# The input's rows in DRAM: one long row per channel in place of dense blocks, in a grouped 1x1 convolution with GELU

**Profiler page.** How to read it: one execution, slowest core, us unless ns; L and a number is a source line. 1 busy time by engine, 2 the same in 40 slices (tenths; PEclk the granted TensorE clock), 3 DMA queues, 4 the chain that set the end, 5 groups by cost and what they waited for, 6 DMA issues and landing times.

```text
span 202.3 us, 1196 instructions; the slowest of 8 cores (200.5 to 202.3 us)
## 1 busy us (share of the span) xinstructions
PE 128.3 (63%) x256; PEld 39.4 (19%) x256; DVE 88.5 (44%) x128; ACT 68.3 (34%) x65; POOL 0.2 (0%) x4
## 2 busy tenths in 40 slices
PE   0759999999999999999999999999100000000000
PEld 0223223232322222222222222223000000000000
DVE  0126676666666666767676767676200000000000
ACT  0040254545454646454545555595300000000000
POOL 0000000000000000000000000000000000000000
PEclk9988999999999999999999999999955555555555
DMA  5999999999999999999999999999999999999995
GB/s 142 251 318 362 330 356 327 313 335 326 317 335 343 303 279 328 355 323 362 333 345 340 384 392 348 350 357 345 355 350 357 345 349 352 347 362 343 352 369 214
DMA packets 6918, 67.24 MB, mean 332 GB/s; under 512 B 768, under 2 KB 768, under 8 KB 1792
## 3 DMA queue, kind: packets, MB, share of 16 engines
q1 hardware_dynamic: 6048, 64.03, 94.2%
q10 hardware_dynamic: 864, 3.15, 3.8%
HBM read 33.62 MB, written 33.55 MB: 332 GB/s over the span
## 4 chain that ended last, share of the span: by engine, by line
PE 62%; DMA 5%; issue 3%; ACT 1%; DVE 0%; SPq 0%; DVEq 0%; ACTq 0%
PE products L152 58%; DMA places<-x 5%; PE parked L152 4%; ACT places L176 1%; DVE places L163 0%; SPq L129 0%; DVEq L161 0%; ACTq L174 0%
## 5 line engine op out<-in xcount | busy, mean ns | idle before, releaser
L152 PE MATMUL products<-places,weights_head 128*128 128x512 f32 x240 | 117.3, 611 | 5.2
L163 DVE TENSOR_TENSOR places<-products,places 128x512 f32<-128x512 f32 x120 | 82.9, 691 | 39.6 <-PE products L152 39.6
L176 ACT ACTIVATE places<-places 128x1024 f32<-128x1024 f32 x60 | 63.3, 1057 | 65.1 <-DVE places L163 65.1
L152 PEld LDWEIGHTS products<-places,weights_head 128*128 128x128 f32 x240 | 35.7, 188 | 86.8 <-issue 86.8
L152 PE MATMUL parked<-places,weights_head 128*128 128x512 f32 x12 | 7.3, 761 | 2.5 <-DMA places<-x 2.4
L152 PE MATMUL products<-weights_head 128*128 128x512 f32 x4 | 3.7, 1080 | 6.4 <-DMA weights_head<-wc_head 6.4
L163 DVE TENSOR_TENSOR parked<-parked,places 128x512 f32<-128x512 f32 x6 | 4.2, 699 | 5.6 <-PE parked L152 5.6
L163 DVE TENSOR_TENSOR weights_head<-products,weights_head 128x512 f32<-128x512 f32 x2 | 1.4, 691 | 9.5 <-PE products L152 9.5
L176 ACT ACT_TABLE_LOAD x1 | 1.3, 1283 | 11.0 <-DVE weights_head L163 11.0
L152 PEld LDWEIGHTS parked<-places,weights_head 128*128 128x128 f32 x12 | 2.5, 230 | 8.0 <-issue 8.0
L176 ACT ACTIVATE places<-parked 128x1024 f32<-128x1024 f32 x3 | 2.8, 1015 | 0.0
## 6 DMA issues: line engine op xcount, KB each, us to landing
places<-x SPq DMA_DIRECT2D x21, 1536.0 KB, 50.1
out<-places SPq DMA_DIRECT2D x19, 1536.0 KB, 46.4
out<-places ACTq DMA_DIRECT2D x6, 512.0 KB, 22.9
weights_head<-wc_head SPq DMA_DIRECT2D x1, 576.0 KB, 5.2
out<-weights_head SPq DMA_DIRECT2D x1, 512.0 KB, 45.5
```

Source lines behind the costliest of these rows:

```text
L152: nc.tensor.matmul(product(u, n, first), weights, cells(u, first, BANK), start=True, stop=True).then_inc(product_ready, 1)
L163: nc.vector.tensor_tensor(total, product(u, n, first), cells(u, first, BANK), ADD).then_inc(sum_ready, 1)
L176: nc.scalar.activation(result(u, first, PIECE), source, GELU).then_inc(gelu_ready, 1)
```

**Starting point.**

| | before |
|---|---|
| time, median of 3 runs | 204.27 us (203.56 to 204.59) |
| the profiled execution's own time | 203.83 us |
| its span on the slowest core | 202.3 us (the eight cores: 200.5 to 202.3 us) |
| busy: TensorE, VectorE, ScalarE | 128.3, 88.5, 68.3 us |
| moved by DMA | 67.24 MB, mean 332 GB/s |
| HBM read, written | 33.62 MB, 33.55 MB |

**Reference program.**

```python
B, C, H, W = x.shape                      # 8, 512, 128, 128, float32
xr = jnp.transpose(x, (0, 2, 3, 1)).reshape(B, H, W, 4, 128)
out = jnp.einsum('bhwij,ijk->bhwik', xr, wc)          # four groups of 128 channels
out = out.reshape(B, H, W, C).transpose(0, 3, 1, 2)
return jax.nn.gelu(x + out, approximate=False)
```

**Change tried.** The input of a core is one matrix of 128 rows (channels) with all 21 units side by side, and 1344 columns of zeros behind them that nothing reads. A row is (64,512 + 1344) x 4 bytes = 257.25 KB. A load reads 12 KB out of each of the 128 rows; before, it read 128 times 12 KB that lie end to end. The output, the head and the weights lie as before.

```diff
+PITCH = UNITS * WIDE + 1344
-    x = nc.dram_tensor("x", [C * (COLUMNS - HEAD)], fp32, kind="ExternalInput").ap()
+    x = nc.dram_tensor("x", [C, PITCH], fp32, kind="ExternalInput").ap()
     def in_dram(u):
-        block = x[C * u * WIDE:C * (u + 1) * WIDE]
-        return block.rearrange("(c n) -> c n", c=C)
+        return x[:, u * WIDE:(u + 1) * WIDE]
...
-            in_maps.append({"x": np.concatenate([columns[:, a:b].reshape(-1) for a, b in spans[1:]]),
+            channels = np.zeros((C, PITCH), dtype=x.dtype)
+            channels[:, :UNITS * WIDE] = columns[:, HEAD:]
+            in_maps.append({"x": channels,
```

**Effect.** Slower: a run takes 0.80% more time than it did.

| | before | after |
|---|---|---|
| time, median of 7 runs each | 204.20 us | 205.74 us (204.92 to 206.52) |
| ratio, 95% interval | | 1.0080 (1.0058 to 1.0102) |
| span of the slowest core in the profiled execution | 202.3 us | 203.7 us |
| spans of the eight cores, mean | 201.5 us | 202.5 us |
| moved by DMA | 67.24 MB | 67.24 MB |

What follows compares the result with a forecast made beforehand. The prediction took the kernel to be bound by its DMA transfers. Some 30 MB of loads, 92 us at 325 GB/s, would run at 328 to 334 GB/s, saving 1 to 2.5 us: from 204.3 to about 202.3 us, range 197 to 209.

Steps and rivals of the forecast that it cites:

- the transfers bind, and the loads' rate goes straight into the time: Whole span: 16 DMA engines nearly always busy, 67.24 MB at 332 GB/s make 202.3 us; load rate changes reach the time directly.
- rows 12 KB apart that collide: Loads: rows in flight collide in memory, part of the gap to 352 GB/s; a tenth to a third might close.
- The forecast of 1 to 2.5 us less: Loads without stores beside them: some 30 MB, 92 us at 325 GB/s, would take 1 to 2.5 us less.
- the 328 GB/s that it hoped for: Load rate with a tenth of the gap to 352 GB/s closed; low end of 328 to 334 GB/s.
- Dips of the rate in single slices of 5 us: Loads: the deficit against stores comes and goes from slice to slice, down to 279 GB/s; partly read as colliding rows.
- 257.25 KB spreads the rows better, being no round number: DRAM addresses of the loads: rows 257.25 KB apart, not 12 KB, should spread otherwise, for 328 to 334 GB/s.
- the stores and the end stay: Output stores, at 351 and 352 GB/s, and the kernel's end: no change, as with the 5 us start.
- The chance of 0.30 for a kernel slower by over 0.5%: Whole kernel: slower by over 0.5% with 0.30, beside faster by over 0.5% with 0.42 and within 0.5% with 0.28.
- The range: Whole kernel's time: 197 to 209 us around the predicted 202.3 us.

**Why the prediction was wrong.**

The main cause of the measured outcome: with rows 257.25 KB apart the loads are served more slowly and less evenly. (The trace records 16 landings for each load or store, read here as the shares of the 16 DMA engines.) The rate of the loads fell by 0.7% (331.0 against 333.25 GB/s from 10 to 110 us, mean of eight cores), and the last share of the last store landed 1.0 us later, at 202.15 us in place of 201.17, while the first share landed as before (198.6 us). The mean of the 16 shares landed 0.5 us later (200.37, before 199.90): about half of the 1.0 us is the rate, the other half the wider gap between the shares. A kernel whose DMA engines never pause has nothing to hide this behind, so it took 205.74 us in place of 204.20. It is a matter of this spacing, not of rows far apart as such: with rows 252 KB apart, and everything else as in the change, the kernel took 1.0021 of the time before (0.9998 to 1.0044), against 1.0080 (1.0058 to 1.0102) with 257.25 KB. Ratios here are to the time of the kernel before on the same chip.

- **That the transfers bind, and the loads' rate goes straight into the time: right, but not all of it.** The DMA engines were busy throughout, and TensorE's longer wait for its first unit (3.2 us, before 2.4) did not matter. In nine layouts, on each of three chips, the median times stood in the order of the rate of the load stage, while the store stage stayed at 352 to 353 GB/s.
- **That part of the gap between loads (321 to 325 GB/s) and stores (351 and 352 GB/s) comes from rows 12 KB apart that collide, and would close with another spacing: wrong, and the step that failed.** From 30 to 90 us the load rate was 327.5 GB/s before and 329.0 after (mean of eight cores), within the scatter of the cores, and from 10 to 30 and from 90 to 110 us it fell by 9 and 7 GB/s. The forecast of 1 to 2.5 us less started from 325 GB/s, read from one core; the 328 GB/s that it hoped for were there before the change. No spacing of 13.25, 16, 20, 252, 256, 257.25, 260, 261.25 or 264 KB gave a median ratio under 1. Dips of the rate in single slices of 5 us, down to 279 GB/s, were taken for collisions; over the eight cores they stayed with the new spacing (lowest slices of 275 to 314 GB/s, before 279 to 311). Stores of the same dense shape reached 352 GB/s, so the shape alone does not explain the gap. What makes the load stage slower than the store stage was not tested.
- **That 257.25 KB spreads the rows better, being no round number: wrong.** The 16 shares of the first load landed over 3.3 us in place of 1.2. With 4 KB more from row to row (261.25 KB) that fell to 1.9 us and the ratio to 1.0030.
- **That the stores and the end stay: wrong by about half a microsecond.** The store rate stayed, but the shares of the last store landed over 3.5 us in place of 2.6, and the kernel waits for the last one.
- **The chance of 0.30 for a kernel slower by over 0.5%: that is what came.** The range reached up to 209 us, for which the loads would have had to lose over 4% of their rate; no run shows such a loss, the load rate fell by 0.7%. Distance between rows was not the reason: rows 252 KB apart cost 0.2% of the time, not distinct from nothing, and rows only 16 KB apart had the highest ratio (1.0096).

The Trainium skill, in DMA: Bandwidth & Descriptors, section "Latency and other measured facts", reports slower copies with row pitches that are large powers of two, from 512 KiB up, and full rate again with 4 KB more between the rows; it advises such a padding or contiguous tiles. All pitches here are smaller. No layout beat the contiguous blocks, and 4 KB more helped at 257.25 KB (1.0080 and 1.0084, then 1.0030) and at 16 KB (1.0096, then 1.0014). But from 256 to 260 KB and from 260 to 264 KB they changed nothing (1.0068, 1.0068, 1.0073), and they cost 0.5% from 252 to 256 KB (1.0021, 1.0068) and 1.0% from the contiguous 12 KB to 16 KB. The measurement decides: at these pitches that remedy is not general.

What is shown is that the spacing changes the time, in the profiled executions through the read rate and the evenness of the shares, and that distance, gaps, the size of the input and starts off 4 KB boundaries are each too little to explain the loss. Which address bits collide, if any do, is open. The guess that rows lose when their starts nearly coincide within 8 KB fits seven of the eight spacings other than the change, some of which it was made from, and fails with 260 KB (1.0068). Each layout also changes the size of the input and so, perhaps, where the tensors lie in DRAM; that was neither recorded nor varied by itself, and stays a rival.

With rows 256, 257.25 and 264 KB apart the shares of the first loads land far apart in every second load only (3.3 to 3.8 us in the first and third, 1.5 to 1.8 us in the second). With 16 and 260 KB the kernel lost as much without this pattern (of 260 KB only the fastest execution was traced), so it is not needed for the loss. Nor does the unevenness at the end set the time alone: with rows 13.25 KB apart the last store's shares landed 4.3 us apart, more than the 3.5 us with the change, and the ratio was only 1.0027.

**What to carry to other kernels.**

Where the profile shows DMA busy from end to end, a change of DRAM layout moves the time by what it does to the rate of that one direction; compare loads and stores in windows of their own, over all cores, as one core's short windows scatter more than an effect of 1%; and look at when the first and the last share of the last DMA land, as the kernel ends with the last one. A gap between the rates of the load and the store stage was no evidence for bad addresses here, where both streams had the same shape. Dense blocks were never beaten; where rows must be spaced, try two or three spacings that differ by 4 KB, since such pairs differed by up to 1.0% of the time here (12 KB, which is dense, and 16 KB), and in two cases (256 and 260 KB, 260 and 264 KB) not measurably.

**What the runs showed of the hardware.**

- 4 KB more from row to row changed a layout from a ratio of 1.0096 (16 KB) to 1.0014 (20 KB), with 12 KB reads and nothing else altered but the unused memory between the rows.
- With rows 256, 257.25 and 264 KB apart the 16 shares of a load (units are the loads of 1.5 MB, in order) alternate: 3.3 to 3.8 us apart in unit 0, 1.5 to 1.8 us in unit 1, and again 3.3 to 3.7 us in unit 2. Two units in turn start 12 KB apart in every row.
- Loads from all eight cores at once ran at 322 to 334 GB/s for each core, stores at 352 to 353. The Trainium skill, in HBM Reference, section "Specifications (TRN2)", gives about 358 GB/s as a core's share when both cores of a memory domain stream; the stores agree with it within 2%, the loads lie 7 to 10% below it in every layout. From 110 to 125 us, where the last loads and the first stores overlap, each core moved 376 GB/s (mean of eight, before and after the change), 5% above that figure: the measurement decides, and the mixed stage was faster than either direction alone.
- The same kernel took 203.94, 205.34 and 206.93 us on three chips, a difference nearly twice as large as the effect studied.
